# Norms of the early batches inside attention units 4, 5 and 7; gates and routing right behind the last quad; the last band transfers issued by ScalarE

## The diff under test

For batches 0, 1 and 2, DVE computes the second feed-forward's norm inside units 4, 5 and 7, at quads 12 (moments), 13 (root) and 15 (apply). Everywhere the norm's single-tensor instructions become instructions with two tensor operands, one of them a broadcast column. The normed tokens of the early batches go into space of YT, so that the route's tables, the gates' buffers and the sorted tiles' buffers get places of their own. PE turns the three batches around the last quad, into the PSUM tiles CT, ACC0 and CT; DVE copies out the first, ACT the other two. Gates and route stand directly behind the last unit's maxima and shift. The expert weights and biases are all issued ahead of the last skew, the first from one quad earlier. The last unit's bands are issued from ACT's queue instead of SP's. DVE copies the weights for the bands before it forms the reciprocals of the denominators, which go to ACC1. The work set among the tiles stands at earlier tiles. Cut to its core:

```diff
-    NUMERATORS, CPROJ = (6, 10), (8, 12)
-    ADD_X, TURN, GATE, SHIFT, RANK, ROUTE = (9, 13), 16, 17, 18, 20, 21
-    SCATTER_LATE = 27
+    NUMERATORS, CPROJ = (2, 4), (4, 6)
+    ADD_X, TURN, GATE, SHIFT, RANK, ROUTE = (5, 7), 9, 10, 11, 13, 14
+    SCATTER_LATE = 17
+    NORM_IN = {4: 0, 5: 1, 7: 2}
...
-        YT = sb("YT", [P, B * T])
+        YT = sb("YT", [P, EARLY + B * T])
...
             for v in range(UNITS - 1):
                 skew(v, v % 2)
-                bands(v)
+                bands(sp, v)
+            sp.wait_ge(d_used, QUADS * UNITS - 1)
+            load_up(1)
             sp.wait_ge(d_used, QUADS * UNITS)
-            load_experts(1)
-            skew(UNITS - 1, 1)
-            sp.wait_ge(v_done, UNITS)
+            load_down(1)
+            sp.wait_ge(b_used, QUADS * UNITS - 1)
             sp.wait_ge(diff_d, QUADS * UNITS)
             load_biases(1)
-            bands(UNITS - 1)
+            skew(UNITS - 1, 1)
             sp.wait_ge(scattered, 16 * (TILES + EARLY))
...
+            for b in range(1, B - 1):
+                evacuate(1, b)
             exponentials(UNITS - 1, 1)
-            for b in range(B - 1):
-                evacuate(1, b)
             gate_exponentials(1)
+            bands(act, UNITS - 1)
             for c in range(-2, SORTED[1] + 1):
                 silu(1, 0, c, None)
...
-                dve.tensor_scalar(ARG, MOMENTS[:, :, 1], slope, base, ALU.mult, ALU.add)
+                dve.scalar_tensor_tensor(ARG, MOMENTS[:, :, 1], slope, column(EPS[rms]), ALU.mult, ALU.add)
...
-                    last = dve.tensor_scalar(U[:, b * TB + t, :], X[:, b * TB + t, :], MOMENTS[:, t, 0:1],
-                                             ROOT[:, t:t + 1], ALU.subtract, ALU.mult)
+                    last = dve.scalar_tensor_tensor(tokens_of(r, b, t), X[:, b * TB + t, :], MOMENTS[:, t, 0:1],
+                                                    ROOT[:, t:t + 1].broadcast_to([P, D]), ALU.subtract, ALU.mult)
...
                     difference(u, m)
                     task(m - 1, hh, v, vb, u, nxt)
+                    if u in NORM_IN:
+                        early = NORM_IN[u]
+                        if m == 12:
+                            dve.wait_ge(x_added, 4 * early + 4)
+                            norm_moments_of(2, early)
+                        if m == 13:
+                            norm_root(2, early, True)
+                        if m == 15:
+                            norm_apply(2, early)
...
+            dve.wait_ge(u_transposed, 2 * B + 1)
+            dve.wait_ge(diff_d, QUADS * (UNITS - 1))
+            dve.tensor_copy(UT[1][0], LATE_TURNS[0][:, :]).then_inc(first_evacuated, 1)
             task(15, 1, UNITS - 2, B - 1)
             logits(UNITS - 1, 1, 3)
             for m in (0, 1):
                 task(m, 0, UNITS - 1, B - 1)
             dve.wait_ge(flat_written, 16 * (UNITS - 1))
-            for b in range(B - 1):
-                norm(2, b, True)
-                if b == 0:
-                    task(2, 0, UNITS - 1, B - 1)
-            route(1)
-            for m in range(3, 10):
+            route_shift(1)
+            route_pick(1)
+            task(2, 0, UNITS - 1, B - 1)
+            route_rest(1)
+            for m in (6, 7, 8, 9, 3, 4):
                 task(m, 0, UNITS - 1, B - 1)
...
+                    if u == UNITS - 1 and m == QUADS - 1:
+                        pe.wait_ge(diff_b, QUADS * UNITS)
+                        turn(2, 0)
                     reduce_bond(u, m)
...
-            for m in range(5):
-                piece(m, 0, UNITS - 1, B - 1)
+            pe.wait_ge(tanh_done, 4 * UNITS)
+            turn(2, 1)
+            piece(0, 0, UNITS - 1, B - 1)
+            pe.wait_ge(first_evacuated, 1)
+            turn(2, 2)
+            piece(1, 0, UNITS - 1, B - 1)
+            pe.wait_ge(u_evacuated, B + 1)
             for b in range(B - 1):
-                gate(1, b)
+                gate_matmuls(1, b, 1)
+            piece(2, 0, UNITS - 1, B - 1)
             ranks(1)
-            for m in range(5, 10):
+            pe.wait_ge(logits_ready, 4 * UNITS)
+            for m in (3, 4, 6, 7, 8, 9):
                 piece(m, 0, UNITS - 1, B - 1)
             pe.wait_ge(wt_ready, TB * UNITS)
+            pe.wait_ge(recip_done, 2 * UNITS)
```

More of the change, by code:

```diff
@@ L105, in prog, with numbered_rows @@
         M8 = sb("M8", [P, TB, HH])
-        UID = LTF[0][:, 0:TILES * (D + 1)].rearrange("p (n d) -> p n d", d=D + 1)
-        U = UID[:, :, 0:D]
+        def numbered_rows(buffer, first, n):
+            return buffer[:, first:first + n * (D + 1)].rearrange("p (n d) -> p n d", d=D + 1)
+        UID = [numbered_rows(LTF[0], 0, TILES), numbered_rows(YT, 0, EARLY), numbered_rows(LTF[1], EARLY * D, TB)]
         YG = LTF[1][:, 0:TILES * D].rearrange("p (n d) -> p n d", d=D)
-        B1S = YT
         AF = [A[i // 2][:, 2 * (i % 2):2 * (i % 2) + 2, :].rearrange("p i t -> p (i t)") for i in range(8)]
+        B1S = [YT, A[2][:, :, :].rearrange("p i t -> p (i t)")]
         W1F = [R[:, 0:E * FF], A[0][:, :, :].rearrange("p i t -> p (i t)")]
@@ L114, in prog @@
         B2S = [RD, DPAD[1]]
[L115 to L120, removed]
+        UT = [[AF[2][:, 0:T], AF[3][:, 0:T]] * 2,
+              [DPAD[0][:, 0:T], DNOW[0][:, 0:T], SPAD[:, 0:T], DPAD[0][:, 0:T]]]
+        GT = [[buffer[:, first + i * n * E:first + (i + 1) * n * E].rearrange("p (n e) -> p n e", e=E)
+               for i in range(8)] for buffer, first, n in ((AF[5], 0, TILES), (LTF[0], 1024, EARLY), (LTF[0], 2560, TB))]
+        XSF = [AF[4], AF[6]]
+        XS = [[xs[:, i * (D + 1):(i + 1) * (D + 1)] for i in range(UNROLL)] for xs in XSF]
+        XST = [[xst[:, i * P:(i + 1) * P] for i in range(2)] for xst in (AF[6], AF[6][:, 1032:1288])]
+        YB = [[AF[6][:, (2 + i) * D:(3 + i) * D] for i in range(4)],
+              [AF[6][:, 1288 + i * D:1288 + (i + 1) * D] for i in range(4)]]
         HB = [AF[7][:, i * FF:(i + 1) * FF] for i in range(2)]
@@ L125, in prog @@
                [SPAD[:, i * FF:(i + 1) * FF] for i in range(2)]]
[L126 to L142, removed]
+        TABLES = (AF[4][:, 1040:2048], LTF[0])
+        STAT = [t[:, 0:6 * TILES].rearrange("p (k n) -> p k n", k=6) for t in TABLES]
+        POS = [t[:, 192:224].bitcast(u32) for t in TABLES]
+        SCORE = [t[:, 224:256] for t in TABLES]
+        SMALL = [t[:, 256:304].rearrange("p (k e) -> p k e", k=6) for t in TABLES]
+        CNTI = [t[:, 304:312].bitcast(i32) for t in TABLES]
+        EIDF = [t[:, 312:360] for t in TABLES]
+        EID = [t[:, 360:408].bitcast(i32) for t in TABLES]
+        ONES = [t[:, 496:496 + P] for t in TABLES]
+        TRI = [t[:, 624:624 + P] for t in TABLES]
+        MARKS = [AF[2][:, 0:SORTED[0] * E], LTF[0][:, 3072:3072 + (EARLY + E) * E],
+                 LTF[0][:, 752:752 + (TB + E) * E]]
+        NORMS = sb("NORMS", [P, 92])
+        EPS = {True: NORMS[:, 88:89], False: NORMS[:, 89:90]}
+        HALVING = NORMS[:, 90:91].bitcast(i32)
+        MAGIC = NORMS[:, 91:92]
+        PARTS = NORMS[:, 0:48].rearrange("p (n k) -> p n k", k=6)
+        MOMENTS = NORMS[:, 48:64].rearrange("p (n k) -> p n k", k=2)
+        ARG, ROOT, STEP = (NORMS[:, 64 + 8 * k:72 + 8 * k] for k in range(3))
         COLS = sb("COLS", [P, E + 1])
@@ L213, in prog @@
         u_evacuated = sem("u_evacuated")
+        first_evacuated = sem("first_evacuated")
         gate_logits = sem("gate_logits")
@@ L279, in prog, with tokens_of, turned @@
         out_stored = sem("out_stored")
+        def tokens_of(r, b, n):
+            if r < 2:
+                return UID[0][:, b * TB + n, 0:D]
+            return UID[1][:, b * TB + n, 0:D] if b < B - 1 else UID[2][:, n, 0:D]
+        def turned(b, first, width):
+            return YT[:, bass.ds(EARLY + b * T + first, width)]
         def known(u):
@@ L320, in experts_of, with band_slot, bands @@
                 if inside(ph, i, t) and t not in held:
-                    held[t] = engine.value_load(EID[0:1, bass.ds(UNROLL * i + t, 1)], min_val=0, max_val=E - 1)
+                    held[t] = engine.value_load(EID[ph][0:1, bass.ds(UNROLL * i + t, 1)], min_val=0, max_val=E - 1)
             return held.get(c + 1), held.get(c - 1)
+        def band_slot(v, n):
+            return LTS_BW[n - 2] if v == UNITS - 1 and n >= 2 else BWF[n % 2]
+        def bands(queue, v):
+            for op in ("w0", "w1", "w2", "w3", "r0", "w4", "w5", "r1", "w6", "w7", "r2", "r3"):
+                n = int(op[1])
+                if op[0] == "w":
+                    queue.wait_ge(wt_ready, TB * v + n + 1)
+                    for z in range(P // KEYS):
+                        to = bass.AP(tensor=band_d.tensor, offset=(n * P + z * KEYS) * HH * BANDW,
+                                     ap=[[HH * BANDW + 1, KEYS], [BANDW, HH], [1, HORIZON]])
+                        queue.dma_start(to, WT[n % 4][z * KEYS:(z + 1) * KEYS, :, :]
+                                     ).then_inc(band_written[n % 4], 16)
```

(116 more changed lines are left out.)

69 lines of the change are left out of this document (38 added, 31 removed).

## What the kernel has to compute

```python
x = x + 0.5 * ffn(layernorm(x))
x = x + attn(layernorm(x))
x = x + 0.5 * ffn(layernorm(x))

def ffn(x):                                   # 8 experts, top 1, 128 -> 512 -> 128
    xn = x * rsqrt(mean(x * x) + 1e-6) * rms_w
    scores = softmax(xn @ gate_w.T)
    e = argmax(scores)
    return (silu(xn @ W1[e] + b1[e]) @ W2[e] + b2[e]) * max(scores)

def attn(x):                                  # 16 heads, window of 64 earlier tokens
    disp, val = x @ W_disp, x @ W_val
    strain = window(disp) - disp
    bond = gelu(strain @ W_strain + rel_pos_emb @ W_pos) @ W_bond
    damage = sigmoid(gelu(strain @ W_dmg + b_dmg) @ W_dmg_out + b_dmg_out)
    w = softmax(bond - 10 * damage, masked)   # over the window
    return (w * window(val)).sum() @ W_cproj
```

## The kernel as it stood

| | before |
|---|---|
| median of 3 runs | 1552.48 us (1552.39 to 1552.61) |
| the profiled execution's own time | 1545.71 us |
| its span | 1543.9 us |
| busy: PE, DVE, ACT, POOL | 1078.8, 1107.0, 1080.5, 1058.8 us |
| mean granted clock of TensorE | 0.911 of full speed |
| ACT busy in 1140 to 1250 us | 107.63 of 110 us |
| ACT and PE busy in 1300 to 1350 us | 1.65 and 10.63 of 50 us |

### Profiler output for the unedited kernel

How to read it: one execution, slowest core, us unless ns; L and a number is a source line. 1 busy time by engine, 2 the same in 40 slices (tenths; PEclk the granted TensorE clock), 3 DMA queues, 4 the chain that set the end, 5 groups by cost and what they waited for, 6 DMA issues and landing times.

```text
span 1543.9 us, 23675 instructions
## 1 busy us (share of the span) xinstructions
PE 1078.8 (70%) x8994; PEld 538.0 (35%) x8995; DVE 1107.0 (72%) x1729; ACT 1080.5 (70%) x511; POOL 1058.8 (69%) x293
## 2 busy tenths in 40 slices
PE   5149943666768787877876886877787775168974
PEld 4126632111323323323322432332332344146653
DVE  7514457777897897987989789789798876325534
ACT  1014412999999989989999999998999961023431
POOL 0443312999899889979989989978998930612342
PEclk9999975999999889999999999989999996579987
DMA  9111151000353236037036134323604735941132
GB/s 317 36 46 51 50 204 57 1 0 0 108 75 93 73 67 136 1 110 140 26 110 110 56 110 74 92 72 68 136 1 116 159 116 172 140 98 32 42 96 87
DMA packets 131750, 134.24 MB, mean 87 GB/s; under 512 B 74553, under 2 KB 110786, under 8 KB 130370
## 3 DMA queue, kind: packets, MB, share of 16 engines
q1 hardware_dynamic: 126786, 122.83, 32.7%
q0 software_dynamic: 4864, 10.00, 2.2%
HBM read 76.36 MB, written 56.44 MB: 86 GB/s over the span
## 4 chain that ended last, share of the span: by engine, by line
POOL 42%; PE 19%; ACT 14%; issue 11%; DVE 10%; DMA 3%; SPq 1%; DVEq 0%; POOLq 0%; ACTq 0%
POOL A L539 39%; ACT A L601 6%; ACT A L607 6%; PE CT L1136 6%; PE ACC L1157 4%; POOL sorted_tokens L513 2%; PE ACC L1150 2%; DVE LT L745 1%; DMA band<-R 1%; DVE A L905 1%; DVE X L876 1%; PE ACC L1200 1%; DVE A L719 1%; PE MX L1251 1%; DVE RD L975 1%
## 5 line engine op out<-in xcount | busy, mean ns | idle before, releaser
L539 POOL TENSOR_TENSOR A<-DPAD 128x4092 f32<-128x4092 f32 (+5 forms) x96 | 691.9, 7228 | 71.1 <-PE ACC L1200 70.7
L1200 PE MATMUL ACC<-A,WSEL 128*32 128x512 f32 (+15 forms) x4032 | 505.2, 617 | 184.4 <-ACT A L601 154.8
L905 DVE SCALAR_TENSOR_TENSOR A<-SPAD,PCOL,CT 128x1022 f32<-128x1022 f32 (+15 forms) x504 | 596.9, 1246 | 47.6 <-PE ACC L1200 47.4
L601 ACT ACTIVATE A<-A,BDMG 128x3072 f32<-128x3072 f32 (+15 forms) x128 | 456.2, 3564 | 19.4 <-POOL A L539 18.8
L607 ACT ACTIVATE A<-A 128x3072 f32<-128x3072 f32 (+15 forms) x128 | 444.4, 3472 | 23.2 <-DVE A L905 23.2
L1200 PEld LDWEIGHTS ACC<-A,WSEL 128*32 128x32 f32 x4032 | 114.8, 112 | 461.4 <-issue 217.2
L539 POOL TENSOR_TENSOR A<-DPAD,DNOW 128x3072 f32<-128x3072 f32 (+3 forms) x32 | 218.4, 6825 | 58.9 <-DVE DPAD L889 50.2
L576 ACT ACTIVATE A<-A 128x512 f32<-128x512 f32 x88 | 55.4, 630 | 284.7 <-DVE A L862 284.7
L522 POOL DMA_INDIRECT expert_outputs<-A x88 | 85.3, 970 | 209.0 <-DVE A L869 203.3
L513 POOL DMA_INDIRECT sorted_tokens<-LT,A x64 | 62.3, 974 | 95.8 <-DVE A L828 76.9
L857 DVE TENSOR_SCALAR A<-ACC,COLS 128x128 f32<-128x128 f32 x48 | 16.8, 351 | 85.3 <-PE ACC L1143 80.7
(11 more groups left out here) (178 smaller groups left out, 1241.6 us busy)
## 6 DMA issues: line engine op xcount, KB each, us to landing
R<-band SPq DMA_DIRECT2D x32, 1024.0 KB, 7.7
exponentials<-LT SPq DMA_DIRECT2D x8, 2080.0 KB, 6.3
R<-exponentials SPq DMA_DIRECT2D x8, 2048.0 KB, 12.5
band<-R SPq DMA_DIRECT2D x128, 128.0 KB, 6.4
sorted_tokens<-R SPq DMA_DIRECT2D x2, 3096.0 KB, 13.4
A<-sorted_tokens SPq DMA_DIRECT2D x88, 64.5 KB, 1.9
YT<-in_L_ffn_b_dram SPq DMA_DIRECT2D x2, 2048.0 KB, 13.2
LT<-expert_outputs SPq DMA_DIRECT2D x8, 512.0 KB, 5.6
```

The costliest lines, as they stand in the source:

```text
L539: pool.tensor_tensor(DQ[m % 2][:, 0:n, lo:T], one, other, ALU.subtract).then_inc(diff_d, 1)
L601: act.activation(quad, quad, ACT.Gelu, bias=BDMG[:, :], scale=-1.0 if negated(m) else 1.0).then_inc(gelu_d, 1)
L905: last = dve.scalar_tensor_tensor(BQ[m % 2][:, i, lo:T], SPAD[:, PAD - back:PAD - back + T - lo], PCOL[:, HORIZON - 1 - j:HORIZON - j], SP ...
L1200: last = pe.matmul(sums[32 * q:32 * q + 32, cols], WSEL[:, kind, k, :], src, start=(k == 0), stop=(k == 3), tile_position=(0, 32 * q), ski ...
```

## Measured

The kernel needs nearly the same time, 0.46% more.

The changed kernel takes 1559.26 us (median of 5 runs, 1556.92 to 1560.41) against 1552.39 us before in the same comparison (5 runs): ratio 1.0046, 95% interval 1.0032 to 1.0061. It is slower by about 7 us.

The account below looks back on a forecast made before the run. The prediction took the serial chain between the last quad and the second feed-forward's tiles as the part to shorten, with ACT bounding the units. Sum: 1552.5 - 35 - 4 + 5, about 1519 us, range 1503 to 1536.

Parts of the forecast that it names:

- the route begin 28 us sooner: Behind the last quad: with norms gone and turns and copies hidden, the route begins near 1273 or 1274 instead of 1301.5 us.
- the whole stretch would shorten by 35 us: Last quad to sorted tiles: ACT could apply the first silu about 1330 instead of about 1367 us, some 35 us sooner.
- 34 were assumed: Last unit's bands: beginning near 1294 us, they would take the same 34 us as before, now on ACT.
- at once: Behind the scatters, ending near 1315 instead of 1343 us: SP, free of the bands, could fetch sorted tiles without delay.
- the late batch's scatter among the tiles would save 4 us: Among the second feed-forward's tiles: the late scatter falls well before its tiles are wanted, which may save 4 us more.
- I expect 5 us lost in all: Three attention units: about 7.5 us of norm on DVE in each, mostly absorbed because ACT waits little; 5 us lost.
- The way it was said that it could end slower: Quads 12 to 15: DVE falls behind, 23 us of norms show, stretched bands cancel the rest; about 1556 us; slower: 0.05.

## Review

### Why the prediction was wrong

The main cause of the outcome: inside the units, the three first instructions of the norm's root, each on eight columns with both tensors in SBUF, stood until POOL's running difference ended: 14.7 us together in unit 4, 14.3 in unit 5 and 8.7 in unit 7 (there two of the three), where the three take 0.5 us with POOL idle. ACT, the busiest engine of the units (107.63 of 110 us in unit 7 before), waited 53.2 us for DVE's differences in units 4 to 7 instead of 12.4. That made the attention units 43.3 us longer and swallowed the 25.2 us won behind them and the 4.5 won among the tiles.

- **That the norms would leave the path behind the last quad, and the route begin 28 us sooner, was right.** The route's first instruction stood at 1301.54 us with the last tanh at 1254.84, 46.7 us behind it; after the change it begins 19.6 us behind it (1315.34 and 1295.71). That is 27 us.
- **That the whole stretch would shorten by 35 us was too much; it gave 25.2.** The bands began where they were forecast, 39.8 us behind the last tanh (39 were forecast). But they took 43.2 us on ACT's queue where 34 were assumed. Part of this was misread: the 34 are counted from a later line of the chain, and the first band of the kernel before was issued at 1320.31, which makes 37.5 us. Nor could SP fetch tiles "at once" when the scatters end, since it waits for the scattered rows to land, which took a median of 9.3 us from their issue: the last scatter's issue ended at 1358.08, and the first load was issued at 1368.34. The loads then took a median of 10.0 us to land, where they took 4.0 before, and the first tile reached PE at 1378.46. Bands and tile loads now move at the same time. That this is what stretched the loads was not tried. Why the bands took 5.7 us more than before stays open as well: the profile's DMA share while they moved is much the same, 1.19 before and 1.21 after, and they took 39.3 us in the kernel with the roots and applies moved behind the units.
- **That the late batch's scatter among the tiles would save 4 us was right in size:** first tile to end is 176.6 us after 181.1, and PE's one long wait for a sorted tile beyond 1400 us fell from 9.6 to 4.1 us. That the earlier scatter alone did this was not tried.
- **The step that failed is "I expect 5 us lost in all" from norms in the units.** The argument was that ACT waits little for DVE's differences (2.0 us in unit 7) and that a norm costs DVE 7.5 us. Both hold, and as a statement on work the 5 us were not far off: with the moments in the units and with stand-ins of the roots and applies, of the same number and size but with the second tensor in PSUM, the four units are 7.7 us longer than before (506.4 and 498.7). What was missed is that the norms of the kernel before ran while POOL was idle (busy 0.19 us of 1255 to 1300). In the units POOL is busy nearly all the time (450.75 us of 753 to 1254), with one difference of about 7.2 us after another, and the instructions of a chain that have to stand wait for the end of one such difference each. The rest of the forecast was somewhat too good as well: even with the roots and applies out of the units the gain was 24.9 us, not the 33.5 of the forecast.
- **The way it was said that it could end slower** (DVE falls behind in quads 12 to 15 and all 23 us of norms show, about 1556 us) came near in time by luck. DVE did hold up ACT in those quads, but not by the norm's work: with the same amount of work and nothing standing the units became 7.7 us longer, and most of the 43.3 us are waiting.

The proof is in three measurements. Among single instructions put into the kernel before, a sum of two SBUF tensors of eight columns, begun 2.81 us into a difference of POOL, took 4.42 us and ended with it; with its second tensor in PSUM, at the same point, 0.15. With the roots and applies moved behind POOL's last difference, the kernel took 1520.8 us against 1545.7 for the kernel before in that comparison (ratio 0.984), and the four units were 3.6 us longer than before instead of 43.3. With work of the same size put back into the units, its second tensors in PSUM, it took 1530.4 us, and none of the 60 instructions stood (164 ns at most for eight columns).

The Trainium skill states the rule in SBUF — State Buffer, section "Who interferes with whom": VectorE and GpSimd share one pair of SBUF ports, held by one of them for a whole instruction; a VectorE instruction with two SBUF inputs contends with a GpSimd instruction that reads SBUF, while one with at most one SBUF input, outside the modes that use both ports, does not. The traces agree: 4.42 us for the first kind, 0.15 for the kind with PSUM, and the norm's batch statistics, which read one SBUF tensor, took under a running difference of POOL what they take with POOL idle (8 in 1.64 us).

That the norm was rewritten to two-tensor forms did not help: the old form with one SBUF tensor and scalars stood as well, 4.83 us for a 128x128 apply and 4.41 for eight columns. The same section of the Trainium skill lists copies and the scalar forms among those that can take both ports; the trace agrees for the scalar forms, and no copy was tried.

### What to carry to other kernels

Before work is moved into the shadow of a busy GpSimd, look where each VectorE operand lies: durations taken while GpSimd is idle do not hold there for instructions that read two SBUF tensors, nor for scalar forms from SBUF to SBUF, and a chain of small ones can pay up to one GpSimd instruction each. Put one of the two tensors in PSUM, or place such work where GpSimd has run out. Such a wait does not show as idle time but as the duration of the instruction: compare the least and the most of one line (166 and 7012 ns here) and set the ends of the long ones beside the ends on the other engine.

### What the runs showed of the hardware

- A VectorE instruction of 128x8 elements can show 7.01 us in the profile and count as busy, while it stands; DVE's busy time rose from 1107.0 to 1143.8 us so.
- When POOL has its next instruction ready, VectorE gets in one standing instruction per POOL instruction: three in a row ended at 866.22, 873.27 and 878.85 us, one at each end of a POOL difference, and POOL's own three differences took 21.20 us, 7.07 each, no more than usual.
- A scalar form on a single SBUF tensor stands even with eight columns, and even where its input is one int32 column broadcast (4.41 us both).
- One such instruction alone was nearly free, where a chain of three was not. With single instructions put into units 4 to 7 of the kernel before, of which four stood for 19.3 us together, these units became 2.1 us longer (500.9 and 498.7). The whole kernel took 1550.38 us in its one run beside 1545.66, with runs of before from 1543.41 to 1548.84.
